# Per-head q·k sums taken by VectorE from transposes instead of by TensorE matmuls, and an earlier, longer gather ring

## The diff under test

In the large tiles TensorE transposes the four 128x128 pieces of `prod` into bank 6 (A, read out by then) instead of multiplying them with `headsum`; VectorE copies only the gate sums, signals that copy, and then reduces the transposed bank (128x512) to 8 sums. The factor 1/32 moves from `headsum` into the `prod` instruction. `aqk` waits for the reduction, and A of the next tile waits for it too. Small tiles keep the matmuls. The gathered halves lie in a ring of 16 in the place of `x1`; 12 of them are gathered before the loop (8 before), and the others are spread as three each in steps 0 and 1 and then three in two steps, so that the last of the 39 is issued in step 15; before, step s gathered tile s+4, until step 18.

```diff
--- before.py
+++ after.py
@@ -39,7 +39,8 @@
 LNT = (NT, (TOPK * (NTOK - DN * P) + E * (P - 1)) // P)
 FROM = (0, DN)
 WAYS = (1, 4)
-RG, RB, RY = 4, 4, 3
+RG, RB, RY = 8, 4, 3
+RU, HEAD = 2 * RG, 12
 PAIRS = TOPK * NTOK
 EPS = 1e-5
 CELL_EPS = 1e-6
@@ -210,7 +211,7 @@
         wbuf = blocks[:].rearrange("p m n -> p (m n)")
         rbuf = wbuf[:, 0:RB * REC].rearrange("p (b n) -> p b n", b=RB)
         wdbuf = wbuf[:, RB * REC:RB * (REC + CH * D)].rearrange("p (b c d) -> p b c d", b=RB, c=CH)
-        xg = sb("xg", [P, RG, HV, D])
+        xg = x1[:].rearrange("p i d -> p (i d)")[:, 0:RU * D].rearrange("p (u d) -> p u d", u=RU)
         yx = sb("yx", [P, RY, 2, TS])
         pre = sb("pre", [P, 2, CH, TS])
         def tiles(buf, n):
@@ -230,7 +231,7 @@
             return t.rearrange("p b c t -> p (b c t)").rearrange("p (b t) -> p b t", t=n)
 
         th2, hh2 = (rows(t, I) for t in (thz, hs))
-        hT2 = xg[:].rearrange("p b h d -> p (b h d)").rearrange("p (b t) -> p b t", t=I)
+        hT2 = sb("hT2", [P, R2H, I])
         thd = rows(thc, 2 * I)
         hhd = [rows(t, 2 * I) for t in (zz, cask, ca, prod)]
         rows2 = rhs32[:, 0:(TT - DN) * (D + 1)].rearrange("p (i d) -> p i d", d=D + 1)
@@ -333,6 +334,7 @@
         IG = [t[:, :, I:I + NH] for t in VP]
         QK = [t[:, :, I + NH:I + 2 * NH] for t in VP]
         IQ = [t[:, :, I:I + 2 * NH] for t in VP]
+        QT = A.rearrange("p (h n) -> p h n", h=HV)
         Y, XT = YX[:, 0:TS], YX[:, TS:2 * TS]
 
         GUd = [[bank[b][:, :] for b in pair] for pair in ((1, 2), (5, 6))]
@@ -382,6 +384,14 @@
         def unit(j):
 
             return HV * j if j < NBIG else j + NBIG
+
+        def cell_base(j):
+
+            return K * j + min(j, NBIG)
+
+        def tile_of(u):
+
+            return u // HV if u < HV * NBIG else u - NBIG
 
         def first(buf, j):
 
@@ -578,7 +588,7 @@
             select(headmask[:], [[DH, 2]], DH - 1, -1)
             done(g.memset(headsum[:], 0.0))
             for c in range(CH):
-                g.tensor_scalar(headsum[:, c, 2 * c:2 * c + 2], headmask[:], DH ** -0.5 / 4, None, ALU.mult)
+                g.tensor_copy(headsum[:, c, 2 * c:2 * c + 2], headmask[:])
             done(g.tensor_scalar(centre[:].rearrange("p (k r) -> p k r", k=2),
                                  headmask[:].unsqueeze(2).to_broadcast([P, 2, DH]), -1.0 / DH, None, ALU.mult))
             done(g.tensor_tensor(centre[:], centre[:], ident[:], ALU.add))
@@ -620,16 +630,18 @@
                 fold_z(e)
 
 
-            def gather1(j):
-
-                if not tile1(j):
-                    return
-                b = j % RG
-                at_least(pool, s_xtp[0], j - RG + 1)
-                for h in range(halves(j)):
-                    g.indirect_dma_start(
-                        xg[:, b, h, :], None, xrows,
-                        bass.IndirectOffsetOnAxis(ap=gidx[0][:, unit(j) + h:unit(j) + h + 1], axis=0)).then_inc(s_gath[0][b], 16)
+            def gather_step(u):
+
+                k = u - HEAD - 6
+                return (u - HEAD) // 3 if k < 0 else 2 + (2 * k + 1) // 3
+
+            def gather1(u):
+
+                j = tile_of(u)
+                at_least(pool, s_xtp[0], max(j - RG, tile_of(u - RU) if u >= RU else -1) + 1)
+                g.indirect_dma_start(
+                    xg[:, u % RU, :], None, xrows,
+                    bass.IndirectOffsetOnAxis(ap=gidx[0][:, u:u + 1], axis=0)).then_inc(s_gath[0][j % RG], 16)
 
             def scatter1(j):
 
@@ -644,8 +656,8 @@
 
             pool.wait_ge(s_rows[0], 16)
             pool.wait_ge(s_gi[0], 1)
-            for j in range(RG):
-                gather1(j)
+            for u in range(HEAD):
+                gather1(u)
             pool.wait_ge(s_idx[0], 1)
             for s in range(NT + 2):
                 if tile1(s):
@@ -655,7 +667,9 @@
                     g.tensor_tensor(rh[:, 0:n], c2ve[:, 0:n], neghalf[:, 0:n * NH].rearrange("p (h k) -> p h k", h=n),
                                     ALU.pow).then_inc(s_rh, 1)
                 scatter1(s - 2)
-                gather1(s + RG)
+                for u in range(HEAD, NA):
+                    if gather_step(u) == s:
+                        gather1(u)
 
             def second_rows(c):
 
@@ -815,7 +829,7 @@
                     a.activation(sq[:, 0:halves(s), :], VC[b][:, 0:halves(s)], ACT.Square,
                                  scale=DH ** -0.5).then_inc(s_sq, 1)
                     act.wait_ge(s_nig, s + 1)
-                    at_least(act, s_cell, K * (s - 1) + CELL_NRM)
+                    at_least(act, s_cell, cell_base(s) - K + CELL_NRM if s else 0)
                     a.activation(eig[:, 0:halves(s)], nig[:, 0:halves(s)], ACT.Exp).then_inc(s_eig, 1)
                 if active1(1):
                     j = s + 1
@@ -1108,6 +1122,8 @@
                 b, r = s % 2, s % RB
                 if tile1(s):
                     at_least(pe, s_prod, s)
+                    if 0 < s <= NBIG:
+                        pe.wait_ge(s_cell, cell_base(s - 1) + 1)
                     for c in range(CH):
                         pe.wait_ge(s_ca, CH * s + c + 1)
                         ins = project(A, s, KQ, ca[:, b, c, :], c)
@@ -1125,8 +1141,11 @@
                     pe.wait_ge(s_prod, s + 1)
                     for h in range(halves(s)):
                         for c in range(CH):
-                            ins = t.matmul(QK[b][:, h, :], prod[:, b, c, h * P:(h + 1) * P], headsum[:, c, :],
-                                           start=(c == 0), stop=(c == CH - 1), skip_group_check=True)
+                            if s < NBIG:
+                                ins = t.transpose(QT[:, h, c * P:(c + 1) * P], prod[:, b, c, h * P:(h + 1) * P], ident[:])
+                            else:
+                                ins = t.matmul(QK[b][:, h, :], prod[:, b, c, h * P:(h + 1) * P], headsum[:, c, :],
+                                               start=(c == 0), stop=(c == CH - 1), skip_group_check=True)
                     ins.then_inc(s_qk, 1)
                 if tile1(s + 1):
                     j = s + 1
@@ -1163,7 +1182,7 @@
                     pe.wait_ge(s_gath[0][j % RG], landed(j))
                     at_least(pe, s_yx, s + 2)
                     for h in range(halves(j)):
-                        ins = t.transpose(XT[:, h * P:(h + 1) * P], xg[:, j % RG, h, :], ident[:])
+                        ins = t.transpose(XT[:, h * P:(h + 1) * P], xg[:, (unit(j) + h) % RU, :], ident[:])
                     ins.then_inc(s_xtp[0], 1)
                 if tile1(s + 1) and s != -1:
                     gated_input(s + 1)
@@ -1507,7 +1526,7 @@
                 up, back, ahead = tile1(s), tile1(s - 1), tile1(s + 1)
                 kb, kr, nb = (s - 1) % 2, (s - 1) % RB, (s + 1) % 2
                 n, kn = halves(s), halves(s - 1)
-                base = K * s
+                base = cell_base(s) + (1 if s < NBIG else 0)
 
                 def h1_chunk(c):
                     return v.scalar_tensor_tensor(h1[:, c, 0:kn * P], VT[kb][:, c, 0:kn * P], rbuf[:, kr, ON + c:ON + c + 1],
@@ -1516,7 +1535,8 @@
                 if up:
                     dve.wait_ge(s_a, s + 1)
                     at_least(dve, s_qk, s - 1)
-                    v.tensor_tensor(first(prod[:, b], s), first(A.rearrange("p (c t) -> p c t", c=CH), s), first(ca[:, b], s), ALU.mult).then_inc(s_prod, 1)
+                    v.scalar_tensor_tensor(first(prod[:, b], s), first(A.rearrange("p (c t) -> p c t", c=CH), s), DH ** -0.5 / 4, first(ca[:, b], s),
+                                           ALU.mult, ALU.mult).then_inc(s_prod, 1)
                     dve.wait_ge(s_thz, s + 1)
                     at_least(dve, s_hs, s - 1)
                     v.scalar_tensor_tensor(first(zz[:, b], s), first(thz[:, b], s), 1.0, first(Z.rearrange("p (c t) -> p c t", c=CH), s),
@@ -1532,10 +1552,16 @@
                                     ss[:, 0:kn].unsqueeze(3).to_broadcast([P, kn, NH, DH]), ALU.mult).then_inc(s_vs, 1)
                 if up:
                     dve.wait_ge(s_qk, s + 1)
-                    v.tensor_copy(iq[:, 0:n], IQ[b][:, 0:n]).then_inc(s_iq, 1)
+                    if s < NBIG:
+                        v.tensor_copy(iq[:, :, 0:NH], IG[b]).then_inc(s_iq, 1)
+                        v.tensor_reduce(qks, QT.rearrange("p h (k d) -> p h k d", d=DH), AXX, ALU.add).then_inc(s_cell, 1)
+                    else:
+                        v.tensor_copy(iq[:, 0:n], IQ[b][:, 0:n]).then_inc(s_iq, 1)
                     dve.wait_ge(s_iq, s + 1)
                     v.scalar_tensor_tensor(nig0[:, 0:n], iq[:, 0:n, 0:NH], -1.0, rbuf[:, r, IB:IB + NH].unsqueeze(1).to_broadcast([P, n, NH]),
                                            ALU.mult, ALU.subtract).then_inc(s_cell, 1)
+                    if s < NBIG:
+                        dve.wait_ge(s_cell, base)
```

## The program it belongs to

```python
up = layernorm(x) @ w_up;  x_m, z = up[:, :256], up[:, 256:]
conv = x_m * conv_w[:, -1] + conv_b;  conv_act = conv * sigmoid(conv)
q, k, v = headwise(conv_act, q_w), headwise(conv_act, k_w), headwise(x_m, v_w)   # blocks of 4
ig = concat([q, k, v]) @ ig_w + ig_b                                             # 4 heads
qk = sum(q * k, per head of 64) * 64 ** -0.5
normalizer = maximum(abs(qk), exp(-ig))
h = (qk / (normalizer + 1e-6))[..., None] * v          # per head
hn = (h - mean(h)) * rsqrt(var(h) + 1e-5) * on_w       # per head
y = x + ((hn + skip_w * conv_act) * silu(z)) @ w_down
out = out + we[:, None] * y                            # we: the router's weight
```

## The kernel as it stood

| what | value |
|---|---|
| median of 3 runs (lowest to highest) | 337.28 us (336.69 to 337.36) |
| the profiled execution: time, span | 337.38 us, 335.1 us |
| busy over the whole span: PE, PEld, DVE, ACT, POOL | 93%, 74%, 67%, 55%, 64% |
| first loop in the trace, first to last `rh` start | 62.12 to 196.48 us |
| starts of `rh` in the large steps | 62.12, 68.84, 75.63, 82.51, 89.32, 96.14, ..., 143.76, 150.49, 157.29, 163.95 us |
| starts of `rh` in the small steps | 170.01, 175.10, 180.07, 184.04, 188.23, 192.42, 196.48 us |
| first eight gathers | issued from 45.30 to 55.27 us |
| granted TensorE clock, mean | 0.988 of full speed |

### Its profile

The page is one execution under the profiler, slowest core; times in us unless marked ns, Lnnn a source line. Parts: engine busy times, 40 slices in busy tenths (PEclk is TensorE's granted clock), DMA queues, the critical chain, the costliest instruction groups (busy, mean ns, idle before and its releaser), DMA issues.

```text
span 335.1 us, 7118 instructions
## 1 busy us (share of the span) xinstructions
PE 310.3 (93%) x1949; PEld 247.7 (74%) x1949; DVE 225.6 (67%) x880; ACT 184.2 (55%) x524; POOL 214.0 (64%) x252
## 2 busy tenths in 40 slices
PE   8999986899999999999897888998999999999973
PEld 3799965789999999998786874856656576666632
DVE  4998942688888888888888962989945532223206
ACT  2937764677767765666466622664222348666500
POOL 7899974448888888877787451447773035565620
PEclk9969999999999999999999999999999999999999
DMA  7970319024887785633444305101111212222135
GB/s 204 341 244 1 127 32 331 13 103 148 307 312 284 262 304 172 231 120 115 173 143 179 121 18 200 67 0 51 53 58 41 64 41 80 73 87 73 48 113 225
DMA packets 27382, 46.57 MB, mean 139 GB/s; under 512 B 4304, under 2 KB 15376, under 8 KB 27216
## 3 DMA queue, kind: packets, MB, share of 16 engines
q1 hardware_dynamic: 17360, 28.45, 24.1%
q0 software_dynamic: 4256, 8.74, 8.1%
q10 hardware_dynamic: 5728, 8.93, 7.5%
HBM read 15.90 MB, written 14.87 MB: 92 GB/s over the span
## 4 chain that ended last, share of the span: by engine, by line
PE 49%; POOL 17%; DVE 12%; issue 10%; DMA 7%; ACT 3%; SPq 1%; POOLq 0%; DVEq 0%; ACTq 0%
PE psum L1099 13%; POOL xslots L680 7%; POOL yrows L686 5%; PE psum L1262 4%; PE psum L1128 4%; PE psum L1118 4%; PE psum L1156 4%; PE psum L1122 4%; DMA blocks<-yrows 3%; PE psum L1145 2%; POOL rh L655 2%; PE psum L1281 2%; PE psum L945 2%; PE psum L997 1%; DVE x L1591 1%
## 5 line engine op out<-in xcount | busy, mean ns | idle before, releaser
L686 POOL DMA_INDIRECT yrows<-yx,sid x31 | 29.6, 956 | 36.3 <-ACT yx L911 34.0
L655 POOL TENSOR_TENSOR rh<-c2ve,neghalf 128x8 f32<-128x8 f32 (+1 forms) x23 | 35.7, 1552 | 21.5 <-DVE c2ve L1571 21.4
L630 POOL DMA_INDIRECT xg<-xrows,gidx x39 | 38.6, 989 | 12.5 <-issue 11.0
L641 POOL DMA_INDIRECT yrows<-yx,sidx x39 | 39.4, 1009 | 10.6 <-issue 9.0
L1099 PE MATMUL psum<-yx,blocks 128*128 128x256 f32 (+1 forms) x184 | 43.2, 358 | 1.6 <-DMA blocks<-rec 1.6
L815 ACT ACTIVATE x1T<-psum 128x512 f32<-128x512 f32 (+1 forms) x23 | 12.2, 533 | 44.3 <-DVE iq L1535 44.3
L1619 DVE TENSOR_TENSOR x1T<-psum,xn 128x256 f32<-128x256 f32 x31 | 13.2, 425 | 33.2 <-ACT xn L905 33.1
L1099 PEld LDWEIGHTS psum<-yx,blocks 128*128 128x128 f32 x184 | 29.4, 192 | 3.4 <-issue 1.8
L1262 PE MATMUL psum<-rec,yx 128*128 x62 | 31.9, 597 | 0.0
L1187 PE MATMUL psum<-x1T,rec 128*128 128x512 f32 x64 | 29.5, 596 | 0.0
L1099 PE MATMUL psum<-wraw,blocks 128*128 128x256 f32 (+1 forms) x92 | 21.5, 356 | 5.8 <-DVE wraw L1580 5.8
(11 more groups left out here) (268 smaller groups left out, 832.1 us busy)
## 6 DMA issues: line engine op xcount, KB each, us to landing
blocks<-rec SPq DMA_DIRECT2D x23, 523.0 KB, 4.0
xslots<-frow ACTq DMA_DIRECT2D x6, 1032.0 KB, 4.6
blocks<-yrows SPq DMA_DIRECT2D x7, 512.0 KB, 5.5
blocks<-wd SPq DMA_DIRECT2D x23, 128.0 KB, 3.8
wraw<-in_L_attn_w_up SPq DMA_DIRECT2D x4, 512.0 KB, 6.0
blocks<-xslots SPq DMA_DIRECT2D x31, 64.5 KB, 1.8
x<-in_L_attn_hidden_states SPq DMA_DIRECT2D x4, 256.0 KB, 5.1
rec<-in_L_ffn_w_gate SPq DMA_DIRECT2D x1, 1024.0 KB, 11.2
```

The source lines that it names most:

```text
L630: g.indirect_dma_start(xg[:, b, h, :], None, xrows, bass.IndirectOffsetOnAxis(ap=gidx[0][:, unit(j) + h:unit(j) + h + 1], axis=0)).then_in ...
L641: g.indirect_dma_start(yrows[0], bass.IndirectOffsetOnAxis(ap=sidx[0][:, unit(j) + h:unit(j) + h + 1], axis=0), yx[:, (j + 2) % RY, 0, h * ...
L655: g.tensor_tensor(rh[:, 0:n], c2ve[:, 0:n], neghalf[:, 0:n * NH].rearrange("p (h k) -> p h k", h=n), ALU.pow).then_inc(s_rh, 1)
L686: g.indirect_dma_start(yrows[1], bass.IndirectOffsetOnAxis(ap=sid[:, j:j + 1], axis=0), yb2[:, j % R2Y, :], None).then_inc(s_scat2[j % R2Y ...
```

## A guess before measuring

The prediction took a TensorE-VectorE circle as the bound, with GpSimd a second bound of the same length: 337.3 - 2.9 (large steps) - 2.0 (small steps) = 332.4 us, range 330.3 to 334.9.

## On the chip

The edit saved 1.3% of the run time.

| | median us | lowest to highest |
|---|---|---|
| kernel before | 337.28 | 336.69 to 338.88 (5 runs) |
| changed kernel | 334.61 | 333.29 to 338.69 (5 runs) |

The ratio is 0.9868, 95% interval 0.9822 to 0.9915: 2.7 us faster. Single times scatter by more than that, since TensorE is granted a lower clock in changing stretches: the execution of 338.69 us was granted half the clock from 20 to 30 us, ahead of the loop.

A forecast was written before the change was run, and what follows sets the result against it.

The forecast's parts named there:

- The large steps: Circle of TensorE and VectorE in the first loop: -0.43 - 0.19 - 0.17 + 0.61 = -0.18 us a step, 16 times, -2.9 us.
- a copy 0.43 us earlier: VectorE's copy of the sums: starts near 126.54 instead of 126.97, as transposes take 0.60 us where matmuls took 1.03.
- a path behind it 0.25 us longer: VectorE after the copy: new reduction adds 0.61 us, while waits of 0.19 before `var` and 0.17 after the copy go.
- the way to slower that was feared: Large steps: reduction on top in full, copy not released sooner; 16 times +0.25 us, 339.3 us; slower given 0.05.
- TensorE doesn't bind: TensorE in a large step: loses 0.43 us of work and is not what limits the step.
- GpSimd lets the circle go: GpSimd in large steps: 1.5 gathers a step instead of 2 take about 0.6 us off, so it no longer holds them.
- The four extra gathers ahead of the loop: GpSimd before the first power: the added gathers fit in the 6.85 us that it waited there.
- The small steps: End of the loop: gathers vanish, steps of 4.97 us or more become 4.19; about 2.0 us over three steps.

The follow-up runs named there:

- the repeat: The changed kernel, unaltered, executed again and profiled for the rows after the change: 335.08 us, span 333.0 us, loop 130.97 us from first power to last.

## Review

### Why the forecast had the mechanism right and the gain too large

The forecast was 332.4 us from 337.3: 2.9 us from the large steps and 2.0 from the small ones. Measured were 334.61 us, 2.7 us less than before and 0.3 us under the upper end of the stated range (330.3 to 334.9).

**Main cause.** A large step of the first loop is bounded twice, and the change moves both bounds. One is the circle A (TensorE's product of `ca` with the folded matrix), gate and q·k sums on TensorE, then copy, per-head scalars and `ca` on VectorE with ScalarE beside it, then A again. The other is the issue of two scatters, two gathers and one power on GpSimd. Before, a step took 6.79 us in the mean. With the transposes alone GpSimd held the middle steps at 6.92 to 6.99 us, and 15 steps took 101.91 us against 101.83; with the earlier gathers alone they took 101.83; with both 98.77. The 3.06 us between are the gain of the change. Without gathers from step 2 on they took 98.59, so the circle holds them now.

**The large steps: right.** Forecast were -0.18 us a step, as four transposes end earlier than eight 4-column matmuls, and as the squares run beside the new reduction, whose price they pay in part. Measured were -0.20. The terms held too: forecast were a copy 0.43 us earlier and a path behind it 0.25 us longer. The copy came 0.68 us after the start of the transposes instead of 1.08 us after that of the matmuls, and the path from it to the next reduction grew from 0.83 to 1.04 us. VectorE's two waits of together 9.6 us (for the q·k sums and for the squares) vanished, and 6.8 us of new busy time took their place. So the way to slower that was feared, the reduction in full on top of a copy that comes no sooner, did not come about. With the gathers from step 2 on left out, a reduction over half of each sum (0.41 us instead of 0.68) shortened the step by 0.09 us, so the reduction is on the circle; ScalarE's squares and activations, started by the copy, bound the step just behind it. TensorE doesn't bind, as forecast, but it was close: before, its weight loads for A began 0.12 us after the last ones had ended, in the changed kernel 0.43. As an estimate from these rows, shortening VectorE's part alone would have given some 0.12 us a step before TensorE's own work held it; the change takes work off TensorE too. A matmul with 4 columns is no small one: four products were eight instructions that held TensorE for 0.90 us, from their start to that of the next group, and the four 128x128 transposes were four instructions that held it for 0.48. The Trainium skill, page "TensorE: Matmul & The Clock Gate", section "Part 4: PE-mode transpose", gives about 275 ns for a 128x128 transpose inside a kernel, in bf16; this trace agrees with 281 ns in fp32.

**GpSimd lets the circle go: right.** The forecast took 1.5 gathers a step instead of 2 for enough relief. In the changed kernel the powers are 6.33 and 6.87 us apart in turn, late behind two gathers and caught up behind one, and the mean is the circle's. The four extra gathers ahead of the loop fit, as forecast: the first power came at 61.86 us (62.12 before).

**The small steps: mis-sized, -2.0 us forecast, -0.33 measured.** Two errors. First, the forecast let the gathers vanish from the small steps, and didn't price that two of them are left in step 15, at the border where steps become short. They held back the power of step 16, so that it came 7.34 us after the last one instead of 6.06 as before, which ate most of what the next two steps gained (3.98 and 4.19 us instead of 5.09 and 4.97). With the last gathers moved up so that step 15 has none, the stretch fell from 32.20 to 30.99 us. Second, even with no gathers at all there it took 30.97, so at most 1.56 us were to be had. The forecast priced three steps by the difference of 4.97 us or more and 4.19, and left out that the step of 3.97 us behind them was already the catching up of a late power.

**After the loop: not in the forecast, +1.55 us in the trace.** From the last power to the end the repeat of the changed kernel took 140.17 us and the kernel before 138.62. The windows of the repeat (length, busy time of PE, PEld, DVE, ACT and POOL with counts, granted clock, DMA share, GB/s):

```profile
210.00:215.00 5.00, 3.90 (x33) 3.56 (x33) 4.76 (x25) 4.05 (x11) 2.99 (x5) 1.00 0.01 3
215.00:220.00 5.00, 5.00 (x16) 2.58 (x16) 3.82 (x19) 1.87 (x5) 1.75 (x3) 0.66 0.00 0
```

and of the kernel before:

```profile
215.00:220.00 5.00, 4.23 (x32) 3.51 (x31) 4.52 (x27) 4.24 (x11) 2.56 (x4) 1.00 0.00 0
```

The granted clock falls to 0.66 in one window, which is part of the time at 1.2 GHz instead of 2.4. What that costs is seen in the first wide matmuls of the section (L1187 before, L1206 changed):

```profile
215.47 3.66 PE L1206 MATMUL psum<-x1T,rec 128*128 128x512 f32 x4
```

The first four took 1.96 us in the kernel before and 3.66 us here, 1.70 us more; the next four took 1.88 us in both. The instructions of that section are the same in both kernels. In the window ahead of the fall TensorE was busy for 3.90 of 5 us; but with the last gathers earlier it was 4.23 us ahead of the fall, the same as before from 215 to 220 us, where the clock stayed, so the busy time of one window doesn't tell the two apart. The clock fell there in both traces of the changed kernel, with the last gathers earlier and with the transposes alone, but not in the two without gathers from step 2 on, nor before, nor with the ring alone. The stretch from the last power to the end was 140.2 us in the repeat and with the last gathers earlier, 140.7 in the other trace of the changed kernel and 141.5 with the transposes alone; in the four traces without the fall it was 138.4 to 138.8. So the drop takes back some 1.5 us of the loop's 3.4 where it comes. It doesn't always come: two runs of the changed kernel, 333.29 and 333.34 us, had a mean clock of 0.997, against 0.993 in the repeat, and the faster lies the full 3.4 us under the fastest of before (336.69). Whether the change makes the drop likelier, or how often it comes, stays open; nothing was run that moves this stretch alone.

### To carry to other kernels

Before an engine is relieved, find the second bound of the same length: here each half of the change showed no gain alone and both together gave 3 us, so neither could have been judged by itself. Price the steps at the border of a loop one by one: two background issues that a 6.6 us step hides are in full view in a 5.5 us step. A saving of several equal steps is read from the whole stretch, since a short step behind long ones is often their echo.

### What the runs showed of the hardware

The same power of GpSimd on 128x8 took from 1.68 to 2.39 us over all traces, for the most part by what VectorE did when it started. Timeline of the changed kernel's repeat about two powers:

```profile
120.98 0.42 DVE L1606 SCALAR_TENSOR_TENSOR wraw<-xn,pre 128x256 f32<-128x256 f32 x1
121.15 1.78 POOL L667 TENSOR_TENSOR rh<-c2ve,neghalf 128x8 f32<-128x8 f32 x1 [0.38 <-DVE c2ve L1597]
121.31 0.69 DVE L1603 TENSOR_TENSOR x1T<-h,wraw 128x512 f32<-128x512 f32 x1
...
127.91 0.69 DVE L1603 TENSOR_TENSOR x1T<-h,wraw 128x512 f32<-128x512 f32 x1
128.03 2.11 POOL L667 TENSOR_TENSOR rh<-c2ve,neghalf 128x8 f32<-128x8 f32 x1
```

The first starts while VectorE still multiplies two operands in SBUF for 0.25 us (120.98 + 0.42 = 121.40), the second with 0.57 us of such a product to go (127.91 + 0.69 = 128.60). Less that time, both are the same: 1.78 - 0.25 = 1.53, 2.11 - 0.57 = 1.54. In the kernel before, a power at 123.37 us lay behind a product that ended at 123.52 and took 1.69, and 1.69 - 0.15 is 1.54 again. So these powers ended 1.54 us after VectorE's instruction had ended, as if they stood still until then. That is not the whole of it: with the transposes alone, a power that started at 109.75 us, when VectorE's last such product had ended at 109.49, took 1.69 us and not 1.54. The Trainium skill, page "SBUF — State Buffer", section "SBUF: two separate sides", says that a VectorE instruction with two SBUF inputs and a GpSimd instruction that reads SBUF contend for their shared port pair, which is an exclusive lock for the whole instruction of the one that starts first, and that the other fully blocks. The trace agrees for the power that comes second, to 0.01 us in the three above. It differs for VectorE: the next product with two SBUF inputs started at 121.31 us, beside the power, and took 0.69 us like the others; there the measurement decides. No run changed the inputs of these instructions, so the cause is read from the rows and not tested.

Unexpected was also the fall of the granted clock after the loop: it was in four of eight traces, whose kernels differ only in what runs 20 us and more ahead of it, and where it came it decided a good part of how much of the loop's gain reached the time. With one or two traces of each kernel, the rows don't tell chance from cause.
